# Leaky rectification of a graph layer's row and column sums: one parametric ScalarE function for a ScalarE and two VectorE instructions

**Trace summary.** How to read it: one execution, slowest core, us unless ns; L and a number is a source line. 1 busy time by engine, 2 the same in 40 slices (tenths; PEclk the granted TensorE clock), 3 DMA queues, 4 the chain that set the end, 5 groups by cost and what they waited for, 6 DMA issues and landing times.

```text
span 1651.8 us, 31690 instructions
## 1 busy us (share of the span) xinstructions
PE 1577.8 (96%) x10716; PEld 1232.6 (75%) x10716; DVE 1189.1 (72%) x3787; ACT 1024.9 (62%) x2381; POOL 736.4 (45%) x1607
## 2 busy tenths in 40 slices
PE   4799999999999999999999999999999999999987
PEld 3677878778787877878687787877878777787855
DVE  6586876859687686866859687686867868687663
ACT  2266583856739566593856748576593856748473
POOL 0055362544526355362644526365362644626362
PEclk7799999999999999999999999999999999999999
DMA  4000000000000000010000000000010000000000
GB/s 159 1 14 27 14 20 23 25 27 27 27 14 14 26 27 27 14 36 17 15 27 26 27 14 14 26 27 27 13 40 14 14 27 26 27 14 14 1 14 13
DMA packets 30191, 39.52 MB, mean 24 GB/s; under 512 B 2000, under 2 KB 21456, under 8 KB 30032
## 3 DMA queue, kind: packets, MB, share of 16 engines
q1 hardware_dynamic: 30032, 37.49, 6.9%
HBM read 29.10 MB, written 8.39 MB: 23 GB/s over the span
## 4 chain that ended last, share of the span: by engine, by line
PE 92%; ACT 3%; DVE 3%; issue 1%; POOL 0%; DMA 0%; SPq 0%; ACTq 0%; POOLq 0%; DVEq 0%
PE bank L366 28%; PE bank L386 27%; PE bank L468 14%; PE bank L461 8%; PE bank L479 7%; PE bank L490 4%; PE bank L399 3%; ACT ht L539 1%; PE bank L421 1%; ACT probs_t L609 0%; DVE g L781 0%; DMA probs_t<-in_L_gnn_bk_dram 0%; ACT scores L597 0%; ACT ctx_n L616 0%; DVE z L732 0%
## 5 line engine op out<-in xcount | busy, mean ns | idle before, releaser
L665 POOL TENSOR_SCALAR scores<-scores,inverse 128x512 f32<-128x512 f32 x512 | 382.0, 750 | 134.4 <-DVE inverse L837 131.5
L832 DVE CUSTOM_DVE_ANT_0 scores<-bank,adj 128x512 f32<-128x512 f32 x512 | 335.1, 683 | 79.4 <-PE bank L461 79.3
L597 ACT ACTIVATE scores<-scores,minus_peak 128x512 f32<-128x512 f32 x512 | 368.5, 724 | 30.4 <-POOL minus_peak L660 30.4
L646 POOL TENSOR_SCALAR var_eps<-mean_var 128x1 f32<-128x1 f32 x256 | 66.9, 261 | 572.2 <-DVE mean_var L718 570.6
L609 ACT COPY probs_t<-bank 128x512 f32<-128x512 f32 x512 | 281.4, 595 | 62.6 <-PE bank L468 62.4
L468 PEld LDWEIGHTS bank<-ident,scores 128*128 128x128 f32 x2048 | 227.6, 140 | 95.9 <-issue 39.8
L468 PE MATMUL bank<-ident,scores 128*128 128x128 f32 x2048 | 279.5, 276 | 3.0 <-POOL scores L665 3.0
L386 PE MATMUL bank<-gg,alpha 128*128 128x257 f32 x1024 | 238.7, 386 | 5.2 <-DVE alpha L793 2.7
L386 PEld LDWEIGHTS bank<-gg,alpha 128*128 128x128 f32 x1024 | 193.1, 192 | 44.5 <-issue 17.8
L539 ACT ACTIVATE ht<-bank 128x512 fp32r<-128x512 f32 x128 | 71.0, 594 | 173.3 <-PE bank L399 173.3
L366 PE MATMUL bank<-wg,ht 128*128 128x258 f32 (+1 forms) x768 | 165.8, 352 | 12.7 <-DVE dmax L887 12.1
(11 more groups left out here) (112 smaller groups left out, 2510.0 us busy)
## 6 DMA issues: line engine op xcount, KB each, us to landing
adj<-in_adj_dram SPq DMA_DIRECT2D x16, 1024.0 KB, 5.3
x_raw<-in_x_dram SPq DMA_DIRECT2D x16, 512.0 KB, 3.9
out_dram<-x SPq DMA_DIRECT2D x16, 512.0 KB, 2.9
probs_t<-in_L_gnn_Wk_dram SPq DMA_DIRECT2D x4, 256.0 KB, 6.4
probs_t<-in_L_gnn_Wv_dram SPq DMA_DIRECT2D x2, 256.0 KB, 6.2
probs_t<-in_L_gnn_W_dram SPq DMA_DIRECT2D x1, 512.0 KB, 5.8
probs_t<-in_L_gnn_bk_dram SPq DMA_DIRECT2D x3, 128.0 KB, 6.9
probs_t<-in_L_gnn_aw_dram SPq DMA_DIRECT2D x1, 256.0 KB, 6.8
```

Of the source, the lines that this page charges most:

```text
L597: act.activation(scores[:, s, :], scores[:, s, :], ACT.Exp, bias=minus_peak[:, s:s + 1], accum_out=sums[:, s:s + 1]).then_inc(done["exp"], 1)
L665: pool.tensor_scalar(scores[:, s, :], scores[:, s, :], inverse[:, s:s + 1], 0.0, ALU.mult, ALU.add)\
L832: dve.tensor_tensor_reduce(scores[:, s, :], bank[b][:, :], adj[par][:, r, :], MASK_SCALE, LOWEST, ALU.mult, ALU.max, peak[:, s:s + 1]).the ...
```

**Starting point.**

- median of 3 runs: 1653.53 us
- the profiled execution: 1653.57 us, span 1651.8 us
- TensorE (PE) busy: 1577.8 us, 96%
- VectorE (DVE) busy: 1189.1 us, 72%
- ScalarE (ACT) busy: 1024.9 us, 62%
- GpSimd (POOL) busy: 736.4 us, 45%
- chain that ended last: PE 92%, ACT 3%, DVE 3%, issue 1%

**Reference program.**

```python
def _L0_gnn_ref(X, A, Wv, bv, aw, ab, Wk, bk):
    Xw = X @ Wv + bv
    sj = Xw @ aw[:d, 0]
    si = Xw @ aw[d:, 0]
    e = jax.nn.leaky_relu(sj[:, None, :] + si[:, :, None] + ab[0], negative_slope=0.2)
    alpha_matrix = A * jnp.exp(e)
    transition = alpha_matrix / (jnp.sum(alpha_matrix, axis=-1, keepdims=True) + 1e-12)
    H = 0
    Xk = X
    for k in range(3):
        H = H + Xk @ Wk[k] + bk[k]
        Xk = jnp.einsum('bij,bjd->bid', transition, Xk)
    return jax.nn.relu(H)

h = jnp.maximum(_layernorm(x), 0.0)
x = x + _L0_gnn_ref(h, adj, ...)     # then a tanh attention, an 8-head attention, a mean aggregation
```

**Change tried.** The `e_max` entries leave the list, the `e_low` entries become `e_pre` in the same places, and `e_pre` computes the leaky rectification as the function `Prelu` with slope 0.2. `sj_low` is no longer made.

```diff
-    inverse:7:2 mask:12:2 inverse:8:2 exp:9:2 e_low:0:1 e_low:1:1 scale:6:2 inverse:9:2 mask:13:2 turn:6:2
+    inverse:7:2 mask:12:2 inverse:8:2 exp:9:2 e_pre:0:1 e_pre:1:1 scale:6:2 inverse:9:2 mask:13:2 turn:6:2
...
-    scale:11:2 exp:12:2 g_bias:3:1 e_low:2:1 negate:14:2 inverse:12:2 g_ab:0:1 score:4:2 p_copy:8:2 e_low:3:1
+    scale:11:2 exp:12:2 g_bias:3:1 e_pre:2:1 negate:14:2 inverse:12:2 g_ab:0:1 score:4:2 p_copy:8:2 e_pre:3:1
...
-    p_copy:9:2 e_max:0:1 exp:13:2 mask:18:2 inverse:13:2 exp:14:2 weight:0:2 inverse:14:2 p_copy:10:2
-    p_copy:11:2 exp:15:2 e_max:1:1 mask:19:2 scale:12:2 e_max:2:1 scale:13:2 scale:14:2 turn:12:2 turn:13:2
-    e_max:3:1 turn:14:2 p_copy:12:2 g_ab:2:1 inverse:15:2 negate:17:2 e_exp:0:1 ctx:0:2 scale:15:2 g_copy:1:1
+    p_copy:9:2 exp:13:2 mask:18:2 inverse:13:2 exp:14:2 weight:0:2 inverse:14:2 p_copy:10:2
+    p_copy:11:2 exp:15:2 mask:19:2 scale:12:2 scale:13:2 scale:14:2 turn:12:2 turn:13:2
+    turn:14:2 p_copy:12:2 g_ab:2:1 inverse:15:2 negate:17:2 e_exp:0:1 ctx:0:2 scale:15:2 g_copy:1:1
...
-                    act.activation(alpha[:, i, :], row, ACT.Identity, scale=0.2, bias=sj_low[:, i:i + 1])\
-                        .then_inc(done["e_low"], 1)
+                    act.activation(alpha[:, i, :], row, ACT.Prelu, alpha=0.2, bias=sj[:, i:i + 1])\
+                        .then_inc(done["e_pre"], 1)
                 elif name == "e_exp":
-                    act.wait_ge(done["e_max"], at("e_max", i, g))
+                    act.wait_ge(done["e_pre"], at("e_pre", i, g))
...
                     dve.tensor_scalar(sj[:, i:i + 1], s_col, e_const[:, 0:1], None, ALU.add)
-                    dve.tensor_scalar(sj_low[:, i:i + 1], s_col, e_const[:, 0:1], 0.2, ALU.add, ALU.mult)
...
-                elif name == "e_max":
-                    dve.wait_ge(done["e_low"], at("e_low", i, g))
-                    dve.scalar_tensor_tensor(out=alpha[:, i, :], in0=row, scalar=sj[:, i:i + 1],
-                                             in1=alpha[:, i, :], op0=ALU.add, op1=ALU.max).then_inc(done["e_max"], 1)
```

More of the change, by code:

```diff
@@ L207, in gnn_program @@
         sj = sb("sj", [P, NT])
-        sj_low = sb("sj_low", [P, NT])
         s8 = sb("s8", [P, NT])
@@ L557, in _ @@
                     act.copy(adj_t[par][:, i, :], bank[b][:, :]).then_inc(done["adj_copy"], 1)
-                elif name == "e_low":
+                elif name == "e_pre":
                     if i == 0:
@@ L743, in _ @@
                         dve.wait_ge(done["x1"], at("x1", NT - 1, g - 1))
-                        dve.wait_ge(done["e_max"], at("e_max", NT - 1, g - 1))
+                        dve.wait_ge(done["e_pre"], at("e_pre", NT - 1, g - 1))
                     b = BANKS_OF["g_c", i, g][0][0]
```

**After the run.** Change in run time: -0.33%.

With the change the kernel takes 1648.63 us (median of 7 runs, 1647.67 to 1649.34), against 1653.77 us before (7 runs, 1653.0 to 1654.87). The ratio is 0.9967, with a 95% interval of 0.9956 to 0.9979: 0.33% or about 5 us faster (3.5 to 7.3 us by the interval). The profiled execution took 1649.34 us, its span is 1647.5 us.

What follows compares the result with a forecast made beforehand. The prediction took TensorE to bound the kernel where the change acts (busy 650.06 of 661 us in the steady stretch). From 1653.5 us it took 3.0 us for the fill and 0.1 us for the steady part: 1650.4 us, range 1648.4 to 1652.7.

Steps and rivals of the forecast that it cites:

- within 0.2%: Whole kernel: the outcome class given chance 0.51, against 0.43 for faster (below 1650.2 us) and 0.06 for slower.
- TensorE bounds the steady part, so VectorE's saving there is lost: Steady stretch, 826 to 1487 us: nearly all 54.9 us of maxima become VectorE idle time; 0.1 us gained.
- The first graph's products with the adjacency end 3.0 us earlier: First graph's fill: without maxima, products start at about 36.9 us, ending at about 39.2 instead of 42.16 us.
- What is gained there arrives whole, and no more: Fill behind the first hop: everything hangs on that hop, so its 3.0 us should reach the end whole.
- The strongest rival: ScalarE: 96 table loads, 123 us; a tenth reaching TensorE gives about 1663 us; slower by over 0.2%: chance 0.06.

**Why the prediction was right in its mechanism and wrong in its size.**

The forecast was 1650.4 us, with "within 0.2%" as the likeliest outcome. The measured 1648.63 us is 0.33% below the time before: the sign was right, the likeliest class was wrong. The forecast gain of 3.1 us was 5.1 us. The time still lies in the stated range of 1648.4 to 1652.7 us, 0.2 us from its lower end. That it does is luck: the sum did not have the clock that TensorE won back, and put the steady part too low. The main cause of the measured gain is the first graph's fill: there VectorE's products with the adjacency came behind the maxima, and these behind the weights' preparation, so that TensorE waited 2.47 us (2.44 us in a second trace) and lost clock behind that wait. With the parametric function in that graph alone the kernel gained 4.7 of the 5 us; with it in all other graphs it gained 1.6 us; and with all maxima kept, but the preparation of the second layer's weights moved behind the first graph's products, it gained 4.6 us.

- **TensorE bounds the steady part, so VectorE's saving there is lost: right, though not to the last microsecond.** VectorE's busy time fell by 56.6 us in all. Twelve steps of the steady part became only 0.8 us shorter (1185.16 to 1184.40 us); the forecast had 0.1 us for the steady part. So this term was too small by some 0.7 us.
- **The first graph's products with the adjacency end 3.0 us earlier: right, 2.72 us.** In two traces whose first matmuls started within 0.05 us of each other they ended at 43.94 us before and at 41.22 us with the change. As forecast, they start as soon as VectorE has prepared the weights.
- **What is gained there arrives whole, and no more: this step failed.** The forecast took as the gain the 3.0 us by which the first hop (`hop1`, TensorE's products of the attention matrix with the values) gets its last operand earlier, and put what the wait did to TensorE's speed at nothing. But the wait also cost clock. In the same two traces the granted clock from 43 to 48 us was 0.66 on average before, in part at the lower of its levels of 1.2 and 2.4 GHz, and 1.00 with the change. From the last product to the start of the second hop TensorE took 7.38 us before and 5.86 us after: another 1.52 us. Put to the test in the kernel before, 14 idle transposes in the wait kept the clock full; this stretch took 5.85 us and the kernel gained 1.6 us (0.2 to 3.1 by the interval) with nothing else altered. So the first hop gave 2.72 + 1.52 = 4.24 us where 3.0 were forecast. What the clock takes differs from trace to trace: in the trace of the kernel before that the forecast was made from it is 1.1 us, 6.96 instead of 5.86 us. In the two traces 3.79 us of the 4.24 are left at the end of the fill; the 0.45 us went in the second layer of the first graph, where both are partly at half clock. The rest of the run adds 1.2 us, 0.87 of them in twelve steps of the steady part, which makes the 5.0 us between the spans. The rows that the forecast was worked out from give the granted clock of the steady stretch alone (1.00), and not that of the fill, where the same trace has a mean of 0.56 from 40 to 43 us.
- **The strongest rival, a table reload around each group of the new function: it did not happen.** The trace has one load of 1283 ns before and after, and the function takes 720 ns where the old ScalarE instruction took 717 ns. The Trainium skill ("ScalarE: Activation LUTs", section on table sets) says that cheap functions such as relu and identity are in every table set. The trace shows the same for the parametric one in this kernel: it needs no load of its own beside the exponential and the hyperbolic tangent.

On the clock the Trainium skill ("TensorE: Matmul & The Clock Gate", Part 1) says that the array's clock has two levels and that it follows how busy the engine has been of late. The traces agree: the granted clock was 0.50 from 44 to 46 us, behind the wait of 2.44 us, and 1.00 from 43 to 48 us where the wait was filled or gone.

The two halves of the change gave 4.7 and 1.6 us apart and 5 us together, which the intervals do not tell from a plain sum. In the traces the step of the steady part took 98.63 us when only the later graphs were changed, and 98.70 us when all were, though the program is the same there; no run showed why.

**What to carry to other kernels.**

When TensorE bounds the steady part, look for a gain from a lighter VectorE in the fill, where its instructions stand in one line and TensorE waits for them. There, price a wait of TensorE at its length and at what the clock loses behind it: here 2.72 us of delay cost 4.24 us at the end of the hop. And see whether the order alone does it: moving one block of weight preparation in VectorE's order gave 4.6 us without changing an instruction.

**What the runs showed of the hardware.**

GpSimd became faster though its program did not change. The groups of GpSimd by line, for the kernel with the new function in the first graph alone and for the changed kernel:

```profile
L678 POOL TENSOR_SCALAR scores<-scores,inverse 128x512 f32<-128x512 f32 x512 | 381.8, 750 | 134.3 <-DVE inverse L851 131.3
...
L669 POOL TENSOR_TENSOR x<-x,bias_o 128x256 f32<-128x256 f32 x64 | 53.5, 835 | 0.0
```

```profile
L664 POOL TENSOR_SCALAR scores<-scores,inverse 128x512 f32<-128x512 f32 x512 | 359.6, 708 | 165.6 <-DVE inverse L831 163.8
...
L655 POOL TENSOR_TENSOR x<-x,bias_o 128x256 f32<-128x256 f32 x64 | 47.2, 738 | 0.0
```

With the maxima gone from the steady part, a scaling took 708 ns instead of 750 ns on average and an addition of the bias 738 ns instead of 835 ns, about 28 us less in these two groups. The maxima read two SBUF tensors each; that this is what slowed GpSimd was not tested. The Trainium skill ("GPSIMD Engine Reference", section on specifications) says that GpSimd shares its SBUF interfaces with VectorE, with contention when a VectorE instruction has two SBUF inputs, which agrees with these rows. Little of it can have reached the end: TensorE's waits for the scalings were 3.0 us in all before and 2.7 us with the change.
